# Later membership matrices, and a third scatter chain that ends early, in a decoder layer with experts

## The edit

- `distance` and `membership` of the three membership matrices run in ScalarE's steps 24 to 29 instead of 21 to 26.
- The chains share pairs 0 to 23 as before; pairs 24 to 28 go to chains 0 and 1 in turn. Chain 2 therefore ends with pair 23.
- SyncE reads chain 2's sums on their own, tile t once the down product of pair 25 + t (at most 31) is done. Then it waits for these reads and for the other two chains, and issues the other 16 reads.
- VectorE adds the two halves of chain 2 for four tiles at a time. For each tile it now adds 512 columns to 512 once, where it added 768 to 768 and then 256 to 256.
- TensorE adds to each tile's total three products with the identity (the chain-2 sum inside `summed`, then two), where it added two.

```diff
--- before.py
+++ after.py
@@ -55,7 +55,9 @@
 CHAINS = 3
 SUMMED = 3
 SCATTERED = PAIRS - SUMMED
-MARK_FROM = SCATTERED - 8
+MARK_FROM = SCATTERED - 5
+THIRD_UNTIL = 24
+THIRD_GRP = 4
 AHEAD_OF_SUMS = 5
 NEG = -1.0e30
 PARTS_Q = (0, 1, 2, 0, 1, 0)
@@ -496,12 +498,22 @@
 
             sp.wait_ge(S["wd_mm"], RING + LATE)
             sp.wait_ge(S["gu"][0], fin_base[0])
-            for c in range(CHAINS):
-                sp.wait_ge(S["scat"][c], 16 * len(range(c, SCATTERED, CHAINS)))
+            def load_sums(t, c):
+                sp.dma_start(fin[:, t, 2 * c:2 * c + 2, :],
+                             acc_d[c].rearrange("(r h) d -> r h d", h=2)[t * P:(t + 1) * P]).then_inc(S["gu"][t], 16)
+
+            third = CHAINS - 1
+            sp.wait_ge(S["scat"][third], 16 * length_of_chain(third))
             for t in range(TILES):
-                for c in range(CHAINS):
-                    sp.dma_start(fin[:, t, 2 * c:2 * c + 2, :],
-                                 acc_d[c].rearrange("(r h) d -> r h d", h=2)[t * P:(t + 1) * P]).then_inc(S["gu"][t], 16)
+                sp.wait_ge(S["wd_mm"], min(THIRD_UNTIL + 2 + t, PAIRS))
+                load_sums(t, third)
+            for t in range(TILES):
+                sp.wait_ge(S["gu"][t], fin_base[t] + 16)
+            for c in range(third):
+                sp.wait_ge(S["scat"][c], 16 * length_of_chain(c))
+            for t in range(TILES):
+                for c in range(third):
+                    load_sums(t, c)
             for t in range(TILES):
                 sp.wait_ge(S["fout"], t + 1)
                 sp.dma_start(out[t], fin[:, t, 0, :]).then_inc(S["stored"], 16)
@@ -658,10 +670,10 @@
                 pool.wait_ge(S["yw"], p + 1)
                 if p >= CHAINS:
 
-                    pool.wait_ge(S["scat"][p % CHAINS], 16 * (p // CHAINS))
-                nc.gpsimd.indirect_dma_start(acc_d[p % CHAINS], bass.IndirectOffsetOnAxis(ap=idx_out[:, p:p + 1], axis=0),
+                    pool.wait_ge(S["scat"][chain_of(p)], 16 * before_in_chain(p))
+                nc.gpsimd.indirect_dma_start(acc_d[chain_of(p)], bass.IndirectOffsetOnAxis(ap=idx_out[:, p:p + 1], axis=0),
                                              yw[:, p % YRING, :], None, bounds_check=2 * ROWS - 1, oob_is_err=True,
-                                             compute_op=ALU.add).then_inc(S["scat"][p % CHAINS], 16)
+                                             compute_op=ALU.add).then_inc(S["scat"][chain_of(p)], 16)
 
             for p in range(SCATTERED):
                 scatter(p)
@@ -912,7 +924,7 @@
             def outputs_moved(p):
                 act.wait_ge(S["wd_mm"], p + 1)
                 if p >= YRING:
-                    act.wait_ge(S["scat"][(p - YRING) % CHAINS], 16 * ((p - YRING) // CHAINS + 1))
+                    act.wait_ge(S["scat"][chain_of(p - YRING)], 16 * (before_in_chain(p - YRING) + 1))
 
                 nc.scalar.activation(yw[:, p % YRING, :], slot[p % 2][:, 0:D], ACT.Copy, scale=0.5).then_inc(S["yw"], 1)
 
@@ -1424,13 +1436,16 @@
                 if i >= 1:
                     inner_values(i - 1)
 
+            def third_added(g):
+                ts = range(g * THIRD_GRP, (g + 1) * THIRD_GRP)
+                for t in ts:
+                    dve.wait_ge(S["gu"][t], fin_base[t] + 16)
+                of = fin[:, ts.start:ts.stop]
+                nc.vector.tensor_tensor(of[:, :, 4], of[:, :, 4], of[:, :, 5], ALU.add).then_inc(S["fadd"], 1)
+
             def halves_added(t):
                 dve.wait_ge(S["gu"][t], fin_base[t] + 16 * CHAINS)
-                nc.vector.tensor_tensor(fin[:, t, 0:3], fin[:, t, 0:3], fin[:, t, 3:6], ALU.add).then_inc(S["fpair"], 1)
-
-            def two_added(t):
-                dve.wait_ge(S["fpair"], t + 1)
-                nc.vector.tensor_tensor(fin[:, t, 0], fin[:, t, 0], fin[:, t, 1], ALU.add).then_inc(S["fadd"], 1)
+                nc.vector.tensor_tensor(fin[:, t, 0:2], fin[:, t, 0:2], fin[:, t, 2:4], ALU.add).then_inc(S["fpair"], 1)
 
             def row_stats(t):
                 dve.wait_ge(S["total"], t + 1)
@@ -1446,10 +1461,11 @@
                 nc.vector.tensor_scalar(fshift[:, t:t + 1], fmv[:, t, 0:1], frstd[:, t:t + 1], -1.0, ALU.mult, ALU.mult
                                         ).then_inc(S["fshift"], 1)
 
+            for g in range(TILES // THIRD_GRP):
+                third_added(g)
             for i in range(TILES + 2):
                 if i < TILES:
                     halves_added(i)
-                    two_added(i)
                 if 1 <= i <= TILES:
                     row_stats(i - 1)
                     row_moments(i - 1)
@@ -2020,12 +2036,13 @@
                     pe.wait_ge(S["belongs"], 2 * j + 2)
                     pe.wait_ge(S["yw"], SCATTERED + j + 1)
                     mm(total_of(t), belongs[:, j, t * P:(t + 1) * P], yw[:, (SCATTERED + j) % YRING, :], j == 0, False)
+                pe.wait_ge(S["fadd"], t // THIRD_GRP + 1)
+                mm(total_of(t), ident, fin[:, t, 4], False, False)
 
             def sums_added(t):
                 pe.wait_ge(S["fpair"], t + 1)
-                mm(total_of(t), ident, fin[:, t, 2], False, False)
-                pe.wait_ge(S["fadd"], t + 1)
-                mm(total_of(t), ident, fin[:, t, 0], False, True).then_inc(S["total"], 1)
+                mm(total_of(t), ident, fin[:, t, 0], False, False)
+                mm(total_of(t), ident, fin[:, t, 1], False, True).then_inc(S["total"], 1)
 
             for t in range(AHEAD_OF_SUMS):
                 summed(t)
@@ -2033,6 +2050,21 @@
                 sums_added(t)
                 if t + AHEAD_OF_SUMS < TILES:
                     summed(t + AHEAD_OF_SUMS)
+
+
+def chain_of(p):
+
+    return p % CHAINS if p < THIRD_UNTIL else (p - THIRD_UNTIL) % (CHAINS - 1)
+
+
+def before_in_chain(p):
+
+    return sum(chain_of(q) == chain_of(p) for q in range(p))
+
+
+def length_of_chain(c):
+
+    return sum(chain_of(q) == c for q in range(SCATTERED))
 
 
 def place_of(h):
```

## The program it belongs to

```python
h = silu(einsum('ech,ehi->eci', inp, wg)) * einsum('ech,ehi->eci', inp, wu)
out = einsum('eci,eih->ech', h, wd)                  # 64 experts x 64 slots x 256
g = out_pad[eid, slot] * (w.reshape(-1) * valid)[:, None]
y = zeros((T, Hd)).at[tok].add(g)                    # the scatter-add by token
x = layernorm(x + y)                                 # eps 1e-5
```

## Where the time went without the edit

| What | Value |
|---|---|
| time, median of 3 runs | 338.27 us (337.49 to 339.09) |
| profiled execution, its own time | 338.13 us |
| span of that profile | 336.3 us |
| PE busy | 284.3 us (85%) |
| DVE busy | 231.9 us (69%) |
| ACT busy | 147.5 us (44%) |
| POOL busy | 164.0 us (49%) |
| chain that ended last | PE 48%, DVE 22%, issue 9%, ACT 8%, DMA 5%, POOL 4%, SPq 3% |
| last six of 40 slices (8.4 us each), DMA busy | 0.6, 0.6, 0.6, 0.9, 0.8, 0.1 |
| the same slices, GB/s | 71, 76, 173, 386, 290, 47 |
| the same slices, granted TensorE clock | 0.9, 0.9, 0.9, 0.7, 0.8, 0.7 |

### One profiled run, no edit

The page is one execution under the profiler, slowest core; times in us unless marked ns, Lnnn a source line. Parts: engine busy times, 40 slices in busy tenths (PEclk is TensorE's granted clock), DMA queues, the critical chain, the costliest instruction groups (busy, mean ns, idle before and its releaser), DMA issues.

```text
span 336.3 us, 5791 instructions
## 1 busy us (share of the span) xinstructions
PE 284.3 (85%) x1921; PEld 183.7 (55%) x1921; DVE 231.9 (69%) x538; ACT 147.5 (44%) x264; POOL 164.0 (49%) x176
## 2 busy tenths in 40 slices
PE   7687897899879998789979877589999998996970
PEld 4465555667458666566656545345544554555740
DVE  0858666499966999778991768756877776740891
ACT  3710484228953359652496326200234447640022
POOL 2002023400262765845646257877765488880471
PEclk9996999999999999999979999959999999999787
DMA  7789806399996331636923399559699998666981
GB/s 252 257 227 337 248 3 188 84 304 340 385 319 175 110 117 61 178 87 216 358 77 103 104 266 320 130 156 255 191 209 315 254 153 126 71 76 173 386 290 47
DMA packets 46975, 66.82 MB, mean 199 GB/s; under 512 B 5949, under 2 KB 32828, under 8 KB 46946
## 3 DMA queue, kind: packets, MB, share of 16 engines
q1 hardware_dynamic: 38976, 56.85, 54.5%
q0 software_dynamic: 7248, 9.07, 13.9%
q10 hardware_dynamic: 722, 0.53, 0.5%
HBM read 37.04 MB, written 28.36 MB: 194 GB/s over the span
## 4 chain that ended last, share of the span: by engine, by line
PE 48%; DVE 22%; issue 9%; ACT 8%; DMA 5%; POOL 4%; SPq 3%; POOLq 0%; DVEq 0%; ACTq 0%
PE M L1464 15%; PE O L1464 12%; PE SB L1464 7%; DVE nmax L1033 7%; PE SA L1464 5%; PE O L1967 3%; POOL xin_d L567 3%; SPq L503 3%; DMA early<-acc_d 2%; ACT probs L703 2%; DVE xmax L1024 1%; PE SB L1986 1%; DMA early<-weights 1%; PE M L1668 1%; DMA acc_d<-xp_t,idx_out 1%
## 5 line engine op out<-in xcount | busy, mean ns | idle before, releaser
L567 POOL DMA_INDIRECT xin_d<-row,idx_slot x48 | 47.8, 996 | 26.0 <-issue 12.6
L662 POOL DMA_INDIRECT acc_d<-xp_t,idx_out x29 | 44.9, 1547 | 17.1 <-ACT xp_t L917 6.0
L1464 PE MATMUL M<-middle 128*128 128x256 f32 (+3 forms) x144 | 27.1, 369 | 4.0 <-DVE middle L1106 1.3
L621 POOL TENSOR_TENSOR early<-early 128x1024 f32<-128x1024 f32 x3 | 6.4, 2144 | 39.7 <-ACT early L713 39.7
L1464 PEld LDWEIGHTS M<-middle 128*128 128x128 f32 (+1 forms) x144 | 19.4, 189 | 11.2 <-issue 5.2
L1464 PE MATMUL SA<-early 96*128 96x256 bf16 (+1 forms) x128 | 20.4, 284 | 4.0 <-DVE nmax L1033 1.7
L904 ACT ACTIVATE xp<-M 128x96 f32<-128x96 f32 x32 | 8.0, 249 | 33.7 <-PE M L1464 33.7
L1464 PE MATMUL O<-middle,early 128*128 128x256 f32 (+1 forms) x96 | 21.7, 374 | 1.2 <-DVE middle L1073 0.6
L1033 DVE TENSOR_REDUCE nmax<-SB 128x4 f32<-128x1024 f32 x16 | 19.5, 1219 | 4.5 <-PE SB L1464 4.5
L1464 PE MATMUL SB<-early 96*128 96x256 bf16 (+1 forms) x128 | 20.3, 283 | 2.8 <-DVE nmax L1033 0.8
L1033 DVE TENSOR_REDUCE nmax<-SA 128x4 f32<-128x1024 f32 x16 | 19.5, 1216 | 2.3 <-PE SA L1464 2.3
(11 more groups left out here) (302 smaller groups left out, 677.0 us busy)
## 6 DMA issues: line engine op xcount, KB each, us to landing
acc_d<-zeros SPq DMA_DIRECT2D x3, 2176.0 KB, 17.4
early<-acc_d SPq DMA_DIRECT2D x24, 256.0 KB, 6.1
early<-early SPq DMA_DIRECT2D x46, 128.0 KB, 2.6
xin_d<-zeros SPq DMA_DIRECT2D x1, 5136.0 KB, 19.2
early<-wgu SPq DMA_DIRECT2D x12, 384.0 KB, 7.5
middle<-wgu SPq DMA_DIRECT2D x12, 384.0 KB, 5.8
probs<-xin_d SPq DMA_DIRECT2D x20, 160.5 KB, 4.3
gu_sb<-wgu SPq DMA_DIRECT2D x8, 384.0 KB, 6.3
```

Of the source, the lines that this page charges most:

```text
L567: nc.gpsimd.indirect_dma_start(xin_d, bass.IndirectOffsetOnAxis(ap=idx[:, t, k:k + 1], axis=0), rows[:, t, 0:ROW], None, bounds_check=SLOT ...
L662: nc.gpsimd.indirect_dma_start(acc_d[p % CHAINS], bass.IndirectOffsetOnAxis(ap=idx_out[:, p:p + 1], axis=0), yw[:, p % YRING, :], None, bo ...
L1464: return nc.tensor.matmul(o, l, r, start=start, stop=stop)
```

## Forecast, written ahead of the run

The prediction took the output scatters at GpSimd's pace, then VectorE's adds, to bound the kernel's end. Its terms, -2.2 + 1.0 + 0.6, gave about -0.6 us: 337.6 us, range 335.0 to 340.5.

## Timing with the edit

Change in run time: +0.45%.

The changed kernel takes 340.15 us (median of 38 runs, 336.97 to 343.13) beside 339.0 us for the kernel before in the same comparison. The ratio is 1.0045, 95% interval 1.0025 to 1.0065: slower by about 1.5 us (0.0045 x 339.0). That is clear of the noise, but just under the 0.5% from which this document speaks of a difference. The ratio compares only executions in the chip's faster state, so it isn't the quotient of the two medians. The profiled execution took 337.67 us (span 335.9), one of its shorter ones; another profiled execution of the same kernel took 339.73 us. So the two spans, 336.3 before and 335.9 after, don't show the loss by themselves: it has to be read from stretches of the traces.

A forecast was written before the change was run, and what follows sets the result against it.

The forecast's parts named there:

- The scatters set the end, at GpSimd's pace, and behind them VectorE's adds.: Kernel's end: scatters go out one per 1.86 us, then VectorE sets the pace; moving the membership steps is worth little.
- VectorE's cadence falls and TensorE's fourth product takes part of it: Tail: VectorE from about 2.1 to 1.45 us a tile, TensorE's products about 0.45 us each; 2.2 us gained.
- Two chains and early reads bring the first read 0.5 to 2 us later: Pairs 24 to 28: scatters wait 3.9 us against 3.7, and eight 256 KB reads share the DMA engines; +1.0 us.
- TensorE idles 3 us and then runs at half speed: Before TensorE's first sum in the tail: the half-speed loss, up to 2 us, now lies on the path; +0.6 us.
- The strongest way to slower: Tail: reads hold up three chained scatters by 2 us, TensorE's four products run at half speed; about 340.5 us; slower 0.26.

## Afterwards

### Why the prediction was wrong

The prediction was 337.6 us, a gain of 0.6, in a range of 335.0 to 340.5. The kernel got slower: 340.15 us beside 339.0, ratio 1.0045 (1.0025 to 1.0065). The sign is wrong. That the time still lies in the range is no merit of the working: the range reached 2.2 us above the time of the kernel before that it started from.

**The main cause.** The end of the kernel waits for the last output scatter to land, and that scatter now goes out 10.3 and 11.0 us after scatter 25 in two profiles, where it was 5.6. SyncE's first read of the sums in the tail comes 14.3 and 14.9 us after scatter 25 instead of 9.5: 4.8 to 5.4 us later. Two things make it.

The first is that pairs 24 to 28 alternate between two chains, so a scatter waits for the one two before it. With that alone, and nothing read early, the first read came 2.6 us later (12.06 us after scatter 25) and the kernel was 0.6% slower (1.0023 to 1.0097). All the landings there were short, 3.7 to 3.9 us for scatters 24 to 28. But between a landing and the next scatter of the chain GpSimd takes another 0.84 us (landed 305.51, next scatter 306.35), and once, at scatter 26, 1.42 us (landed 300.25, scatter 301.67). The steps from scatter 24 to 26 and from 26 to 28 took 5.22 and 4.68 us, against 3.70 at GpSimd's own pace: 2.5 us more.

The second is that eight reads of 256 KB run beside these scatters. Single ones then took 6.42 and 6.75 us to land, where the last one, with no read beside it, took 3.84, and two chains hand such a delay straight on: the step from scatter 26 to 28 took 6.82 and 7.59 us instead of 4.68, 2.1 and 2.9 more (in the first of the two the long issue of scatter 27, 2.33 us, may have a share). With only 16 KB per read it was 4.62 again, so this part is the price of the bytes. On three chains reads of the same size left the scatters nearly at their pace (6.3 us) but held up the last landing, 6.3 us instead of 3.8.

**The sum of what was won and lost, from the traces.** The tail reads two accumulators instead of three before the first add: 5.18 us became 3.33 and 3.54, 1.6 to 1.9 won. From the first add to the last statistics, 17.99 became 15.27, 2.7 won. Against 4.8 to 5.4 lost: +0.3 us with the first profile, +1.0 with the second. The many runs without a profile say +1.5; three profiles can't divide the rest.

Point by point:

- *The scatters set the end, at GpSimd's pace, and behind them VectorE's adds.* Right for the kernel before. With the membership steps moved and nothing else, the last scatter stayed 5.6 us after scatter 25 and the time stayed too (0.9994, 0.9954 to 1.0034).
- *VectorE's cadence falls and TensorE's fourth product takes part of it: 14.8 us instead of 17.0, 2.2 won.* Right in mechanism, slightly small: 15.27 instead of 17.99 (the 17.0 was 1 us short of what the trace shows, 310.76 to 328.75). That the first add also comes sooner after the first read was left out: another 1.6 to 1.9 us.
- *Two chains and early reads bring the first read 0.5 to 2 us later, 1.0 in the sum.* This is the step that failed: 4.8 to 5.4 us. It set the landing of 3.9 us against the 3.7 us between two scatters of a chain, 0.2 us a step, as if the next scatter began when the last one landed. The 0.84 us between them was left out; with it a step costs 1.0 us more than the old pace. The trace of the kernel before showed it already, where a chain had to wait early on. Scatter 2, issued at 246.09, landed after 6.1 us, at 252.2, and scatter 5, the next of its chain, waited for it and began at 252.99:

```profile
DMA to landing us min/median/max: 6.1/6.1/6.1
```

```profile
252.99 1.54 POOL L662 DMA_INDIRECT acc_d<-xp_t,idx_out  x1 [1.37 <-DMA acc_d<-xp_t,idx_out]
```

  The delay by the early reads, which it had named, came on top with 2.1 to 2.9 us, more than the top of its range.
- *TensorE idles 3 us and then runs at half speed, 0.6 us.* Didn't happen in the tail. In the changed kernel it idled 0.83 us before the first sum and did its four instructions in 1.13 us, at a granted clock of 1.00. Its closing products start late themselves: they waited 1.27 us for the move of pair 31, which waited for scatter 25, and then 0.51 us for VectorE's add of the third chain's halves. The stretch at half the clock (0.50, 1.2 GHz) came in these products, from 305 to 308 us, ahead of the last landing, where it cost nothing.
- *The strongest way to slower: early reads delay three chained scatters by 2 us, and TensorE runs at half speed, about 340.5 us.* That was the right place, with the delay put at less than half. The half-speed TensorE that it asked for beside this was not there, and its 340.5 us is near the measured 340.15 by luck: a larger loss met a larger gain.

The Trainium skill, "DMA: Bandwidth & Descriptors", section "Latency and other measured facts", states that HBM's access latency is 0.2 us on average and 2 us at high load, and that it dominates a DMA's fixed cost. The traces agree only in direction: a scatter landed after 3.84 us with no read beside it and after 6.42 and 6.75 us under the early reads. In the last of these cases no packet of GpSimd's queue moved from 301.6 to 304.7 us while SyncE's kept the DMA engines 97% busy, so most of that delay passed before the scatter's first packet moved. That it waited for the engines is the plain reading of this; what part HBM's latency had is not shown.

Two things stay open. Whenever scatter 26 had to wait for its chain, in five profiles of four kernels, it began only 1.4 us after that wait had ended, where the gaps of the other scatters near the end are 0.8 us; no row says why. And with early reads of 16 KB scatter 24 landed at 299.3, after 4.4 us instead of 3.8, though the first of these reads was issued 2.2 us behind it; this is the 0.6 us by which the scatters' stretch was longer there (8.62 us) than with two chains alone (8.05), and its cause was not looked into.

### What to carry to other kernels

Before a rotation of dependent DMAs is narrowed, compare pace times chains with the whole step of a chain: the landing and the gap from the landing to the next issue. Here a step took at least 3.8 + 0.84 = 4.7 us; three chains give it 5.55 us (3 x 1.85), two give 3.7, so on two chains every scatter waits, even when nothing else uses the DMA engines. The gap is found in a trace at a place where the chain really waits, since back-to-back issues hide it. Work moved off a tail into the time of the last dependent transfers is paid by them: the shorter tail was worth 1.2% when the scatters were left in peace (and the third chain's sums not read) and -0.45% as built. And when an engine is freed of a wait, ask first what ended last: the 1.62 us of ScalarE and 1.21 us of TensorE taken away here gave no time that could be measured.

### What the runs showed of the hardware

- From the landing of the scatter that GpSimd waits for to the start of its next one it is 0.84 us: 301.85 to 302.69 and 306.70 to 307.54 in two profiles of the changed kernel, 305.51 to 306.35 with two chains alone. Behind an issue that doesn't wait the next one follows after 0.30 us.
- A long add of VectorE can stretch GpSimd's issue of an indirect DMA: 2.33, 1.97 and 2.09 us instead of 1.54, each time when an add of 128x1024 was running as the issue began. Issues that began before such an add kept their length: 1.54 us at 305.70 with the add at 305.79 in the changed kernel, 1.56 at 300.74 with the add at 300.78 under the small reads. By the Trainium skill, "GPSIMD Engine Reference", section "Specifications", GpSimd's SBUF interfaces are shared with VectorE, with contention when a VectorE instruction has two SBUF inputs. These adds have two; the three long issues agree with it, and the others show that running side by side is not enough.
- TensorE's stretch at half the clock need not begin with its first instruction behind an idle stretch. After 3.75 us of idling the kernel before ran its first four at 0.50 of the clock, in 2.08 us. With the membership steps alone it idled 3.65 us and did the same four in 1.22 us, at a granted clock of 1.00 to 311.9; the clock then stood at 0.50 from 312 to 315, and the next six took 2.77 us instead of the usual 1.46. In the kernel before 0.50 lasted from 311.7 to 314.7: the same 3 us, begun a little earlier.
